# Dummy transposes of TensorE become bf16 products of 512 columns in a four-layer kernel on eight cores

**Trace summary.** The page is one execution under the profiler, slowest core; times in us unless marked ns, Lnnn a source line. Parts: engine busy times, 40 slices in busy tenths (PEclk is TensorE's granted clock), DMA queues, the critical chain, the costliest instruction groups (busy, mean ns, idle before and its releaser), DMA issues. The chain is left out here.

```text
span 930.4 us, 16557 instructions; the slowest of 8 cores (919.2 to 930.4 us)
## 1 busy us (share of the span) xinstructions
PE 676.2 (73%) x5133; PEld 335.3 (36%) x5148; DVE 657.7 (71%) x1373; ACT 537.9 (58%) x674; POOL 257.0 (28%) x246
## 2 busy tenths in 40 slices
PE   1224673145768999999975896899999998465776
PEld 0112332122535333333333384533333334344464
DVE  3576757886675799999616567689999962787632
ACT  4867863126834378777871633437777786354422
POOL 1121336445743004000001744300450000354433
PEclk9997788557979699999996897879999999778997
DMA  8994000031024101000002202410100000211000
GB/s 251 338 320 154 18 1 1 0 75 73 1 75 137 35 2 36 2 2 2 2 2 50 97 2 107 116 36 1 36 2 2 2 2 2 79 68 41 1 1 12
DMA packets 18468, 50.77 MB, mean 55 GB/s; under 512 B 3904, under 2 KB 10957, under 8 KB 15950
## 3 DMA queue, kind: packets, MB, share of 16 engines
q1 hardware_dynamic: 18376, 49.70, 16.8%
q10 hardware_dynamic: 8, 0.00, 0.0%
HBM read 45.16 MB, written 4.47 MB: 53 GB/s over the span
## 5 line engine op out<-in xcount | busy, mean ns | idle before, releaser
L2848 ACT ACTIVATE arena<-ps 128x1024 f32<-128x1024 f32 x256 | 247.8, 1022 | 81.6 <-PE ps L2710 81.3
L2796 DVE TENSOR_REDUCE arena<-ps 128x1 f32<-128x512 f32 x448 | 276.1, 682 | 18.3 <-PE ps L2680 16.8
L2726 PE MATMUL ps<-arena 128*32 128x256 f32 x2048 | 162.1, 397 | 3.5 <-ACT arena L2848 1.3
L2680 PE MATMUL ps<-arena 48*128 48x512 bf16 x480 | 156.9, 403 | 2.6 <-DVE arena L2793 1.2
L2710 PE MATMUL ps<-arena 49*128 49x512 bf16 x512 | 117.3, 389 | 4.7 <-ACT arena L2848 4.2
L2680 PEld LDWEIGHTS ps<-arena 48*128 48x128 bf16 x480 | 41.1, 94 | 130.6 <-issue 127.1
L2010 POOL TENSOR_TENSOR arena<-arena,neghalf 128x4 f32<-128x4 f32 (+1 forms) x12 | 16.9, 1406 | 243.3 <-DVE arena L1973 109.9
L2144 PE MATMUL ps<-arena,w 128*128 128x512 bf16 (+1 forms) x236 | 58.7, 410 | 18.9 <-DVE arena L2136 18.0
L2726 PEld LDWEIGHTS ps<-arena 128*32 128x32 f32 x2048 | 43.8, 109 | 72.6 <-issue 67.3
L2642 POOL COPY arena<-arena 128x64 f32<-128x64 f32 x64 | 11.7, 241 | 167.9 <-PE ps L2726 167.6
L1399 PE MATMUL ps<-ident,arena 128*128 128x128 f32 x108 | 20.0, 343 | 48.5 <-DVE arena L1295 18.1
(11 more groups left out here) (396 smaller groups left out, 1219.2 us busy)
## 6 DMA issues: line engine op xcount, KB each, us to landing
arena<-in_ada_w SPq DMA_DIRECT2D x6, 1536.0 KB, 21.5
arena<-in_w SPq DMA_DIRECT2D x7, 1024.0 KB, 10.7
arena<-qk SPq DMA_DIRECT2D x72, 64.0 KB, 2.2
qk<-arena SPq DMA_DIRECT2D x16, 256.0 KB, 2.4
arena<-in_cond_w SPq DMA_DIRECT2D x1, 3584.0 KB, 14.3
arena<-in_w SPq DMA_DIRECT2D x3, 768.0 KB, 7.8
arena<-in_w SPq DMA_DIRECT2D x1, 2048.0 KB, 24.3
arena<-in_ada_w SPq DMA_DIRECT2D x1, 1792.0 KB, 10.5
```

The lines of the kernel that those rows point to most:

```text
L2680: return nc.tensor.matmul(m.ps[:, bank:bank + BANK], q_st[rows, s, j // 2, q * P:(q + 1) * P], k_st[rows, s, j // 2, half * BANK:(half + 1 ...
L2726: mm = nc.tensor.matmul(m.ps[32 * j:32 * j + 32, PV_BANK + cols.start:PV_BANK + cols.stop], v_st[:, h // 2 % 2, t, j, :], prob[:, step % S ...
L2796: nc.vector.tensor_reduce(maxes[:, h % 2, col, half:half + 1], m.ps[:, bank:bank + BANK], AX.X, ALU.max).then_inc(maxed.sem, 1)
L2848: nc.scalar.activation(prob[:, step % SLOTS, 2 * r:2 * r + 2, :].rearrange("p j n -> p (j n)"), m.ps[:, (2 + 2 * r) * BANK:(4 + 2 * r) * B ...
```

**Timings so far.**

| what | before |
| --- | --- |
| time, median of 3 runs | 932.73 us (931.82 to 936.12) |
| span of the profiled execution, slowest core | 930.4 us (all cores 919.2 to 930.4) |
| TensorE busy, share of the span | 676.2 us, 73% |
| VectorE busy | 657.7 us, 71% |
| ScalarE busy | 537.9 us, 58% |
| GpSimd busy | 257.0 us, 28% |
| dummies (line 157) | 270 recorded, 32.1 us busy |
| mean granted clock of TensorE, dies 0 and 1 | 0.881, 0.883 |

**Reference program.**

```python
x = _L0_cond_ref(x, c, ...)   # ternary weights: gates, a recurrent scan, an MLP
x = _L1_cond_ref(x, c, ...)   # dense: norm, 16-head attention, projection, MLP
x = _L2_cond_ref(x, c, ...)   # ternary weights, the same stages
x = _L3_cond_ref(x, c, ...)   # dense, one head of 256 features
# attention in layers 1 and 2 (16 heads of 16 features):
attn = softmax(einsum('blhd,bmhd->bhlm', q, k) * scale)
out  = einsum('bhlm,bmhd->blhd', attn, v).reshape(B, L, D) @ Wproj + bproj
# attention in layer 3:
scores = einsum('bnd,bmd->bnm', Q, K) * D ** (-0.5)
```

**Modification.** Each dummy was a transpose of the fp32 identity (128 columns). It becomes a product of bf16 values, 128 columns of stationary data and 512 moving columns, which writes the whole PSUM bank. The counts go down to about half at nearly every place. In the rows block of the dense layer 1, eight dummies are new, between the first chunk's turned rows and the first products.

```diff
 def keep_warm(nc, m, bank, n):
+    ones = m.ones[:, :].bitcast(BF16)
+    out = m.ps[:, bank * BANK:(bank + 1) * BANK].rearrange("p (a n) -> p a n", a=BANK // (2 * P))
     for _ in range(n):
-        nc.tensor.transpose(m.ps[:, bank * BANK:bank * BANK + P], m.ident[:, :], m.ident[:, :])
+        nc.tensor.matmul(out, ones[:, 0:P], over_tiles(ones, BANK // (2 * P)), start=True, stop=True)
...
# attention_rows
                 if c:
                     pe.wait_ge(*dq_ready.upto(c))
-                    keep_warm(nc, m, 4, 20)
+                    keep_warm(nc, m, 4, 10)
...
             turn(0)
+            if dense:
+                keep_warm(nc, m, 0, 8)
             for c in range(CH):
                 qk_products(c)
             if not dense:
-                keep_warm(nc, m, 4, 40)
+                keep_warm(nc, m, 4, 16)
             for c in range(CH):
                 v_products(c)
             keep_warm(nc, m, 6, WARM_ROWS)
...
-WARM_ROWS, WARM_FIRST, WARM_UNIT, WARM_TURN, WARM_END = 20, 10, 1, 3, 10
+WARM_ROWS, WARM_FIRST, WARM_UNIT, WARM_TURN, WARM_END = 10, 8, 1, 3, 5
...
# projection, layer 2
                 if not dense:
-                    keep_warm(nc, m, 0, 10 if c else 30)
+                    keep_warm(nc, m, 0, 5 if c else 12)
                     turn(c)
-                    keep_warm(nc, m, 0, 8)
+                    keep_warm(nc, m, 0, 4)
...
# wide_attention
                     turn(g)
-                    keep_warm(nc, m, 6 + g % 2, 40 if g == 0 else 24)
+                    keep_warm(nc, m, 6 + g % 2, 18 if g == 0 else 10)
...
# own_projection
             turn_chunk(nc, m, pe, m.o, 0, None, turned, low_ready, OT)
-            keep_warm(nc, m, 0, 10)
+            keep_warm(nc, m, 0, 6)
```

**Estimate beforehand.** The span was taken as a chain of stages, each dummy read where it stands: 3.7 us saved less 1.0 lost, 2.7 net, plus 2.6 from the clock, together 5.3, giving 927.4 us, range 921.0 to 934.0.

**Effect.** The kernel needs nearly the same time, 0.39% less.

| what | before | after |
| --- | --- | --- |
| time, median of 20 runs each | 932.75 us | 929.38 us |
| ratio, with its 95% interval | | 0.9961 (0.9945 to 0.9978) |
| profiled execution, span of the slowest core | 930.4 us | 924.7 us (its own time 926.23) |
| dummies recorded, slowest core | 270, 32.1 us busy | 139, 34.8 us busy |

The change makes the kernel 0.39% faster, 3.4 us; 5.3 were forecast. On another chip the same two kernels stood at 0.9932 (0.9907 to 0.9956). Executions in which one die ran at a lower clock and took longer (two of the twenty after the change) are left out of every ratio and of every mean span, which is the mean over the eight cores and over a kernel's executions.

The account below looks back on a forecast made before the run.

Parts of the forecast that it names:

- First rows stage, layer 1: Layer 1's rows: eight dummies fill TensorE's 3.04 us idle gap, overrun it by 0.4; earlier clock rise wins 1.7, 1.3 net.
- Lengths: Shorter dummies ahead of real work save 0.9 us in layer 2's rows, 0.7 in its projection, about 0.4 twice in wide attention.
- The start of the attentions: Ahead of each attention's first products, 10 dummies become 8 and last 1.8 instead of 1.28 us: 0.5 lost, twice.
- Clock: Layers 1 and 2 attention: if full-width products hold the clock longer, low-clock stretches shorten 1.3 us each, 2.6 in all.
- The way to the other side: Clock falls anyway in sparse products, longer dummies delay both attentions, shorter stages only wait: about 934 us; slower given 0.10.

**Why the prediction was right in its direction, and where its sum went wrong.**

The main cause of the measured gain is that TensorE's clock stays up longer at the starts of the attentions of layers 1 and 2. Time at the low clock there fell from 12.8 to 6.4 us per core in layer 1 and from 12.5 to 6.9 in layer 2, and these stretches became 1.4 and 0.85 us shorter. In a second profile of the changed kernel, on another chip, it was 8.1 and 0.6 us, and the stretches were 1.0 and 2.8 us shorter; over all executions there the cores' mean granted clock was 0.885 against 0.874 before. In the stages, that is 2.3 of the 4.5 us by which the stages compared became shorter, and 3.8 of the 5.6 in the second profile. What low clock costs there can be read from layer 1's attention, whose first stretch lasts 28.1 us on cores with none and 30.4 to 30.7 on cores with 10.2 us of it: about 0.24 us for each.

Which dummies bring this is shown only in part. With 512-column products only in layer 2's rows, at the ends of the rows blocks and at the attentions' start, the kernel took 0.9963 of the time before (0.9939 to 0.9986); the whole change took 0.9961 and 0.9932 on two other chips. With transposes that last as long in the same places it took 1.0011 (0.9982 to 1.0039). Layer 2's attention began with 5.1 us of low clock per core in the mean with products and 16.8 with transposes. But with the transposes TensorE had also stood idle longer ahead of that attention, 3.6 us against 2.4: on every core one issue of the SP queue had taken 1.1 to 1.7 us instead of 0.42 while a transfer of the instruction queue was in flight, and with the products none had. No run separates that idle time from the kind of dummy.

Point by point:

- First rows stage, layer 1. The prediction said: eight new products fill an idle gap of 3.04 us, overrun it by 0.4, bring the clock up earlier and win 1.3 us net. The second chunk's turned rows did come 1.3 us earlier in the mean of the eight cores, and without the overrun: the clock rose while the dummies still ran, which took 2.69 us on the slowest core. At the end of the block 0.7 us of it was left, 1.1 in the second profile. Alone, the eight products gave no gain that can be measured (1.0011, 0.9990 to 1.0031). What they bring shows only together with the longer dummies at the blocks' ends and the attentions' start: a kernel with both of these and nothing else took 0.9981 (0.9962 to 0.9999). Over ten profiles of all the kernels tried, layer 1's attention had 6.4 to 8.5 us of low clock in the four that had both, and 10.2 to 13.8 in the six that had one or neither. Here the kind of dummy does not count: one of the four had transposes of the same length, and the low clock of its first rows stage ended as early.
- Lengths. The prediction took for saved whatever dummies shrink by, where real products stand right behind them: 0.9 us in layer 2's rows, 0.7 in its projection, 0.8 in wide attention. This step failed, since other engines and a queue end these stages. The projection gained 0.0 (15.94 us before and after): in the kernel before, VectorE had ended its work on the rows at 789.30 us and the turned rows began behind the dummies at 789.44; TensorE now waits 0.56 us for VectorE. Wide attention gained 0.48, all from its first dummies (4.53 to 4.05 us); behind the second ones the products wait 0.43 us for VectorE. Layer 2's rows became 1.2 and 1.0 us shorter in the two profiles, near the forecast, but by luck: the block ends when the SP queue has issued the loads of the keys, and it gained the 1.0 us by which one issue of that queue was no longer held up. With all the shortened dummies, but the old ones at the blocks' ends and the attentions' start and without the eight, an issue was still held up; the values were ready 1.5 us earlier and the block lasted as long as before (26.06 against 26.07 us), with a ratio of 0.9986 (0.9962 to 1.0009).
- The start of the attentions. Eight products instead of ten transposes there were to cost 0.5 us each time. From the first of them to the first row maximum, layer 1's attention lost 0.4 us in both profiles, layer 2's 0.5 and 0.0.
- Clock. The prediction gave 1.3 us to each attention as its least certain term. The first stretches became shorter by 1.4 and 0.85 us in the first profile, 1.0 and 2.8 in the second. The size was fair, the picture not: in layer 1 the low clock is not shorter on each core, it is missing on some and whole on others (10.2 to 17.1 us on four cores and none on the other four, where all eight had 10.2 or more before). And in layer 2 the new dummies at the blocks' ends and the attentions' start did not do it alone (1.0010, 0.9987 to 1.0032, with 12.8 us of low clock).
- The way to the other side, longer dummies delaying the attentions while the clock falls all the same, is what the kernel with new dummies only at the blocks' ends and the attentions' start did, though its loss cannot be told from nothing.

So 1.0 us of the forecast 5.3 (0.7 in the projection, 0.3 in wide attention) was hidden behind VectorE from the start. The rest of the gap to the measured 3.4 us (2.1 to 5.1 by the interval) is no larger than what two comparisons of the same pair differ by: the second stood at 0.9932, some 6 us. The gain of 0.39% lies within 0.5%, to which the prediction gave 0.42, and not above it, to which it gave 0.48.

The Trainium skill, "TensorE: Matmul & The Clock Gate", Part 1, gives 426.7 ns from start to start for 512 columns at the lower clock and 215.7 at the full one. The traces agree: the first products of layer 1's rows ran at 0.43 us each before, and ten dummies in a row took 2.32 us after, which is nine steps of 0.216 and 0.38 for the last one.

What stays open: whether the kind of dummy or the idle time ahead of layer 2's attention decides on its clock; why the instruction transfer falls into the queue's chain in some of these kernels and not in others, and whether it is what holds the issue up; and how eight dummies in layer 1's first rows act on an attention that starts some 22 us behind them. No run here shows it.

**What to carry to other kernels.**

Dummy work on TensorE is judged by the clock of the stage that follows and by all dummies on the way to it: two halves of this change (the shortened dummies elsewhere; the eight new ones with those at the blocks' ends and the attentions' start) gave 0.14% and 0.19% by themselves, the whole 0.39 and 0.68% in two comparisons. A dummy that gets shorter saves only what no other engine or queue was busy for; look at what ends last behind it before its length is put into the sum. Two kernels meant to differ in one thing alone can differ in where an instruction transfer falls; compare the issues of the queues before a difference is put down to the edit. Where the clock of a stage differs from core to core, read all cores of a profile before one of them is taken as the rule.

**What the runs showed of the hardware that was not expected.**

- Transposes raised the clock as well as products in one place, and perhaps not in another. After 8 real and 15 dummy transposes (fp32, 128 columns), twelve products of 512 columns ran in 2.75 us, the full clock's pace; yet as dummies in layer 2's rows, at the blocks' ends and at the attentions' start they left 16.8 us of low clock per core where products of the same length left 5.1. The Trainium skill, "TensorE: Matmul & The Clock Gate", Part 4, says that the full clock does not engage for transposes. The first of these runs differs from it, and there the measurement decides; the second would go with it, if the longer idle time ahead of that attention (3.6 us against 2.4) were not the cause.
- A transfer of the instruction queue and a slow issue of the SP queue go together. In layer 2's rows of six of the ten profiles, on all 48 cores, the slowest of the 22 issues took 0.7 to 1.9 us in place of 0.42, with a 16 KB transfer of queue q8 in flight, and the block lasted 25.8 to 26.1 us in the mean. On the 32 cores of the other four profiles no such transfer was in flight along the chain (but for 0.03 us at its start on two cores), no issue took over 0.8 us, and the block lasted 24.9 to 25.3.
- The same program on eight cores of one execution meets the low clock differently: 0 to 20.5 us at the start of layer 2's attention in the changed kernel, with the stage between 38.1 and 44.7 us long.
